# Attention on eight cores: Q heads streamed in chunks among the key blocks, and the output projection and norm of one row block placed between the attention tiles of the next

## The diff under test

The attention half of the kernel is laid out anew.

- The first four Q heads are computed as `xTown` and the first weight chunk arrive in six pieces; the other twelve heads have 512 KB chunks of their own, and alternate with K/V blocks 0 to 5. x for the K/V blocks goes through three buffers, loaded by the queue of SyncE instead of GpSimd's.
- V is computed with x as the stationary operand, 64 matmuls of 128 columns a block, so that it comes out untransposed. K/V blocks 6 and 7 are computed between the 16 attention steps of row block 0.
- The tile loop runs over unit borders with a lag of two steps. `beside(k, t)` puts work of row block k-1 between the steps of row block k: 64 output matmuls into bank 6, the add and statistics, the norm (now one VectorE instruction that writes x1tm) and four groups of transposes. Score banks go from four to three.
- The output weights have four buffers, all loaded during attention. Row blocks 6 and 7 finish in a short tail around the start of the feed-forward part.
- In the feed-forward part the PSUM banks are renumbered, and `hin` is read from HBM in 64 loads of 256 KB instead of 128 of 128 KB.

```diff
         def score_bank(n):
-            return (0, 1, 6, 7)[n % 4]
+            return (0, 1, 7)[n % 3]
...
+        def steps(k):
+            return 16 * (k + 1)
+        def kv_at(blk, v, i):
+            t = 1 + 7 * (blk - 6) + 3 * v
+            return t + (3 * i // 64 if v else 3 * i // 16)
+        def o_at(k, i):
+            if k < J - 1:
+                return 6 + i * (steps(k) - 18) // 64
+            return 6 + i * (steps(k) - 8) // 48 if i < 48 else steps(k)
...
+        def norm_at(k):
+            return steps(k) - 7
+        def xt_at(k, c4):
+            return steps(k) - 5 + c4
...
+            def k_mm(blk, c):
+                m = mm(pb[k_bank(blk)][:], wkB[:, c * 128:c * 128 + 128],
+                       xtb[blk % 3][:, c * 512:c * 512 + 512], c == 0, c == DC - 1)
+                if c == DC - 1:
+                    m.then_inc(tK, 1)
+            def v_mm(blk, i):
+                kt, c = i // 16, i % 16
+                m = mm(pb[v_bank(blk)][:, kt * 128:kt * 128 + 128],
+                       xtb[blk % 3][:, c * 512 + kt * 128:c * 512 + kt * 128 + 128],
+                       wvB[:, c * 128:c * 128 + 128], c == 0, c == DC - 1)
+                if i == 63:
+                    m.then_inc(tV, 1)
...
+                    k_mm(blk, c)
+                for i in range(64):
+                    v_mm(blk, i)
+            for i, (c0, c1) in enumerate(pieces):
+                e.wait_ge(dXT[i], 16)
+                e.wait_ge(dWQ0[i], 16)
+                for c in range(c0, c1):
+                    for h in range(4):
                         for th in range(2):
-                            m = mm(pb[bset + th][:],
-                                   wqb[sl][:, c * 512 + ot * 128:c * 512 + ot * 128 + 128],
+                            m = mm(pb[q_bank(h) + th][:],
+                                   wq0[:, c * 512 + h * 128:c * 512 + h * 128 + 128],
                                    xTown[:, c * 1024 + th * 512:c * 1024 + th * 512 + 512],
                                    c == 0, c == DC - 1)
...
+                        if c == DC - 1:
+                            m.then_inc(tQ, 1)
+            for h in (4, 5, 6):
+                q_head(h)
+            for blk in range(4):
+                kv_block(blk)
+                q_head(7 + blk)
+            q_head(11)
+            kv_block(4)
+            for h in (12, 13, 14, 15):
+                q_head(h)
+            kv_block(5)
...
+            def o_mm(k, i, bank):
+                oc, h = i // 16, i % 16
+                if i == 0:
+                    e.wait_ge(vAT, NG * (k + 1))
+                if h == 0 and k == 0:
+                    e.wait_ge(dWO[oc], 16)
+                m = mm(pb[bank][:], attnT[k % 2][:, h * 128:h * 128 + 128],
+                       woB[oc][:, h * 512:h * 512 + 512], h == 0, h == HN - 1)
+                if h == HN - 1:
+                    m.then_inc(tO, 1)
+            def x1_turn(k, c4, bank):
+                if c4 == 0:
+                    e.wait_ge(vNM, k + 1)
+                for ci in range(4):
+                    c = c4 * 4 + ci
+                    m = mm(pb[bank][:, ci * 128:ci * 128 + 128], x1tm[:, c * 128:c * 128 + 128], IDN,
+                           True, True)
+                m.then_inc(tXT, 1)
+            def beside(k, t):
+                if k == 0:
+                    for blk in (6, 7):
+                        for c in range(16):
+                            if kv_at(blk, 0, c) == t:
+                                if c == 0:
+                                    e.wait_ge(dXTB[blk % 3], 48)
+                                    if blk == 6:
+                                        e.wait_ge(sK, 6)
+                                    else:
+                                        e.wait_ge(vV, 7)
+                                k_mm(blk, c)
+                        for i in range(64):
+                            if kv_at(blk, 1, i) == t:
+                                if i == 0:
+                                    e.wait_ge(sK, blk + 1)
+                                v_mm(blk, i)
+                    return
+                for i in range(64):
+                    if o_at(k, i) == t:
+                        if i == 0 and k == 1:
+                            e.wait_ge(vV, 8)
+                        elif i == 0:
+                            e.wait_ge(vXT, 4 * (k - 1))
+                        elif i % 16 == 0:
+                            e.wait_ge(vO, 4 * (k - 1) + i // 16)
+                        o_mm(k - 1, i, 6)
+                for c4 in range(4):
+                    if k < J - 1 and xt_at(k, c4) == t:
+                        if c4 == 0:
+                            e.wait_ge(vO, 4 * k)
+                        else:
+                            e.wait_ge(vXT, 4 * (k - 1) + c4)
+                        x1_turn(k - 1, c4, 6)
+            e.wait_ge(dCB, 16)
+            e.wait_ge(vInit, 2)
+            e.wait_ge(sQ, 16)
+            e.wait_ge(vQ, 16)
             for k in range(J):
                 for g in range(NG):
                     u = k * NG + g
...
+                    for it in range(4 * (k + 1)):
+                        nn = n_exp(k, g) + it
+                        if g == 0 and it == 0:
+                            e.wait_ge(sK, k + 1)
+                        if nn == 2:
+                            e.wait_ge(vV, 6)
+                        if nn >= 3:
+                            e.wait_ge(sE, nn - 2)
                         cs = cols(k, it)
                         mm(heads(pb[score_bank(nn)])[:, :, cs], kT[:, it * 128:it * 128 + 128],
...
+                           qT4[:, k, 4 * g:4 * g + 4, cs], True, True).then_inc(tQK, 1)
+                        if nn >= 2:
+                            av(*tiles[nn - 2])
                         if it == 3 and u > 0:
                             turn(u - 1)
-                    av(ntile - 2)
-                    av(ntile - 1)
+                        beside(k, 4 * (k + 1) * g + it)
+            av(*tiles[NT - 2])
+            av(*tiles[NT - 1])
+            beside(J - 1, steps(J - 1))
             turn(NU - 1)
-            def x1_turn(k):
...
+            for i in range(64):
+                oc = i // 16
+                bank = (0, 1, 7, 6)[oc]
+                if i == 48:
+                    for c4 in range(4):
+                        x1_turn(6, c4, 2 + c4)
+                    e.wait_ge(vO, 28)
+                o_mm(7, i, bank)
...
             def turned(u):
                 k, g = u // NG, u % NG
-                if u == 0:
-                    e.wait_ge(tQ, 16)
                 e.wait_ge(tAT, u + 1)
...
+                if k >= 2:
+                    e.wait_ge(tO, 4 * (k - 1))
+                e.tensor_copy(attnT[k % 2][:, g * 512:g * 512 + 512],
+                              pb[av_bank(u)][:]).then_inc(vAT, 1)
+            def o_out(k, oc, bank):
+                r = R[:, k * 2048 + oc * 512:k * 2048 + oc * 512 + 512]
+                st = row_stats(k)
+                if oc == 0:
+                    e.wait_ge(pBO, 4 if k < 2 else 16)
+                e.wait_ge(tO, 4 * k + oc + 1)
+                e.tensor_add(r, pb[bank][:], r).then_inc(vO, 1)
+                e.wait_ge(vO, 4 * k + oc + 1)
+                e.bn_stats(st[:, oc * 6:oc * 6 + 6], r).then_inc(vBN, 1)
+                if oc == 3:
+                    e.wait_ge(vBN, 4 * k + 4)
+                    e.bn_aggr(st[:, 24:26], st[:, 0:24]).then_inc(vAggr, 1)
+            def norm(k):
+                st = row_stats(k)
+                e.wait_ge(sRs, k + 1)
+                e.wait_ge(tXT, 4 * k)
+                e.tensor_scalar(x1tm, R[:, k * 2048:k * 2048 + 2048], st[:, 24:25], st[:, 27:28],
+                                op0=ALU.subtract, op1=ALU.mult).then_inc(vNM, 1)
+            def x1_turned(k, c4, bank):
+                e.wait_ge(tXT, 4 * k + c4 + 1)
+                e.tensor_copy(x1T4[:, k, c4 * 4:c4 * 4 + 4, :], heads(pb[bank])).then_inc(vXT, 1)
+            def beside(k, t):
+                if k == 0:
+                    for blk in (6, 7):
+                        if kv_at(blk, 1, 63) == t:
+                            v_out(blk)
+                    return
+                for oc in range(4):
+                    if o_at(k, 16 * oc + 15) == t:
+                        o_out(k - 1, oc, 6)
+                if k < J - 1 and norm_at(k) == t:
+                    norm(k - 1)
+                for c4 in range(4):
+                    if k < J - 1 and xt_at(k, c4) == t:
+                        x1_turned(k - 1, c4, 6)
             e.wait_ge(dMask, 16)
             mask3 = maskP.rearrange("p (h x) -> p h x", h=4)
             for k in range(J):
                 for g in range(NG):
                     u = k * NG + g
...
+                        nn = n_exp(k, g) + it
+                        if it >= 4 * k:
+                            q4 = it - 4 * k
+                            e.wait_ge(tQK, nn + 1)
```

(206 more changed lines are left out.)

373 lines of the change are left out of this document (108 added, 265 removed).

## The computation

```python
q = (x @ Wq.T + bq).reshape(B, T, 16, 128).transpose(0, 2, 1, 3)
k = x @ Wk.T + bk
v = x @ Wv.T + bv
mask = pos[None, :] < pos[:, None]
scores = jnp.where(mask, einsum('bhtd,bsd->bhts', q, k) * scale, -1e30)
attn = softmax(scores) * row_valid
out = einsum('bhts,bsd->bhtd', attn, v) ... @ Wo.T + bo
x = layernorm(x + out)
hidden = fwht(silu(x @ W1.T) * (x @ W3.T))
x = layernorm(x + hidden @ W2.T)
```

## Where the time went without the edit

| what | before |
|---|---|
| median of 3 runs | 2133.92 us (2131.15 to 2137.06) |
| the profiled execution | 2131.87 us |
| span of its slowest core, and of all cores | 2130.3 us, 2120.9 to 2130.3 us |
| PE busy | 1993.7 us, 94% of the span |
| ACT busy | 538.9 us, 25% |
| DVE busy | 334.7 us, 16% |
| POOL busy | 208.1 us, 10% |
| granted TensorE clock, mean | 0.985 to 0.987 |
| HBM read and written | 199.40 MB and 25.17 MB |

### One profiled run, no edit

One profiled execution on the slowest core, in us unless ns is written; L12 is line 12 of the kernel. 1 busy time (PEld: TensorE's weight loads), 2 busy tenths in 40 slices (PEclk: granted clock), 3 DMA queues, 4 the chain that ended last, 5 costly groups with the idle time before them and its releaser, 6 DMA issues.

```text
span 2130.3 us, 32066 instructions; the slowest of 8 cores (2120.9 to 2130.3 us)
## 1 busy us (share of the span) xinstructions
PE 1993.7 (94%) x10848; PEld 950.5 (45%) x10848; DVE 334.7 (16%) x634; ACT 538.9 (25%) x1043; POOL 208.1 (10%) x304
## 2 busy tenths in 40 slices
PE   3879888999899799999999999999999999999997
PEld 1334455555544344444444444444444444444443
DVE  0000232212134301010101010100001310042001
ACT  1111378888802311111111111111111200031001
POOL 1000060000000300000000000000003700020000
PEclk9889999999999999999999999999999999999999
DMA  7623400000030133332332233233323954475543
GB/s 220 198 85 133 158 2 2 2 2 2 2 119 0 43 98 98 98 89 87 98 97 89 87 99 97 89 112 99 97 86 112 324 191 151 153 235 164 151 153 134
DMA packets 89605, 226.67 MB, mean 106 GB/s; under 512 B 11376, under 2 KB 28016, under 8 KB 86640
## 3 DMA queue, kind: packets, MB, share of 16 engines
q0 software_dynamic: 31680, 130.04, 19.5%
q1 hardware_dynamic: 57776, 94.57, 13.9%
HBM read 199.40 MB, written 25.17 MB: 105 GB/s over the span
## 4 chain that ended last, share of the span: by engine, by line
PE 89%; ACT 3%; DMA 3%; issue 2%; DVE 2%; ACTq 0%; POOL 0%; DVEq 0%; POOLq 0%
PE PS L260 89%; ACT GA L695 2%; DMA GA<-XBT 2%; DVE PS L533 1%; DMA GA<-WQS 0%; DMA GA<-HIDD 0%; DVE LNS L569 0%; DVE GA L567 0%; ACT GA L655 0%; DVE LNS L608 0%; ACT GA L704 0%; DVE GA L606 0%; ACT LNS L711 0%; ACT LNS L751 0%; DVE GA L595 0%
## 5 line engine op out<-in xcount | busy, mean ns | idle before, releaser
L260 PE MATMUL PS<-GA 128*128 128x512 bf16 (+2 forms) x10304 | 1961.1, 344 | 90.3 <-ACT GA L695 41.3
L260 PEld LDWEIGHTS PS<-GA 128*128 128x128 bf16 x10304 | 907.7, 98 | 1093.0 <-issue 221.9
L695 ACT ACTIVATE GA<-PS 128x512 bf16<-128x512 f32 (+1 forms) x576 | 279.0, 561 | 61.6 <-DVE PS L533 31.4
L734 ACT ACTIVATE GA<-PS 128x512 f32<-128x512 f32 x128 | 76.4, 597 | 765.6 <-PE PS L260 765.6
L590 DVE TENSOR_TENSOR GA<-GA,PS 128x512 bf16<-128x512 f32 x128 | 88.0, 687 | 816.3 <-PE PS L260 816.3
L745 ACT CAST GA<-PS 128x512 bf16<-128x512 f32 x64 | 37.0, 584 | 255.7 <-PE PS L260 255.7
L260 PE MATMUL PS<-GA,CB 128*128 128x512 bf16 x256 | 96.1, 379 | 1.6 <-DMA GA<-HIDD 1.1
L813 POOL DMA_DIRECT2D GA<-W1S x62 | 32.8, 530 | 610.4 <-PE PS L260 610.4
L829 POOL DMA_DIRECT2D GA<-HIDD x128 | 68.1, 538 | 222.3 <-PE PS L260 201.5
L533 DVE TENSOR_TENSOR PS<-PS,GA 128x128 f32<-128x128 f32 x128 | 36.9, 298 | 304.5 <-PE PS L260 300.6
L728 ACT ACTIVATE GA<-PS 128x512 bf16<-128x512 f32 x128 | 75.8, 593 | 0.6 <-PE PS L260 0.6
(11 more groups left out here) (43 smaller groups left out, 226.2 us busy)
## 6 DMA issues: line engine op xcount, KB each, us to landing
GA<-W2S SPq DMA_DIRECT2D x256, 256.0 KB, 2.9
GA<-W1S POOLq DMA_DIRECT2D x64, 512.0 KB, 4.1
GA<-W3S POOLq DMA_DIRECT2D x64, 512.0 KB, 3.7
GA<-XBT POOLq DMA_DIRECT2D x8, 2048.0 KB, 11.7
HIDD<-GA SPq DMA_DIRECT2D x128, 128.0 KB, 3.4
GA<-HIDD POOLq DMA_DIRECT2D x128, 128.0 KB, 9.6
GA<-WQS POOLq DMA_DIRECT2D x4, 2048.0 KB, 10.3
GA<-WOS POOLq DMA_DIRECT2D x4, 2048.0 KB, 11.0
```

The costliest lines, as they stand in the source:

```text
L260: return e.matmul(out, lhsT, rhs, start=start, stop=stop, skip_group_check=True)
L695: e.activation(heads(p_tile(k, g, it))[:, :, cs], heads(pb[score_bank(nn)])[:, :, cs], AF.Exp, scale=SC).then_inc(sE, 1)
L734: e.activation(silu[n % 2], pb[g_bank(n)][:], AF.Silu).then_inc(sSil, 1)
```

## On the chip

The edit saved 4.8% of the run time.

The changed kernel takes 2032.14 us (median of 4 runs) against 2134.91 us for the kernel before beside it: a ratio of 0.952 with a 95% interval of 0.9501 to 0.9538, 99 to 107 us less.

What follows compares the result with a forecast made beforehand. TensorE was taken to bound the kernel throughout; 144 us lost before, less 6 for V and 72 lost after, gave 66, taken as 74 for overlaps: 2060 us, 8 in 10 between 2032 and 2088.

Steps and rivals of the forecast that it cites:

- sum of 66: Whole kernel: 144 us lost before, less 6 for V and 72 still lost after; taken as 74 for overlapping stalls.
- The start: Before the first matmul: TensorE starts at 31.8 us; after, first pieces near 8 us, load-paced heads, 12 us lost.
- The key blocks: Eight K/V blocks with transposes and an 8.8 us load wait: 95 us for about 59 of matmuls; about 5 lost after.
- a full step of 0.505 us: Attention: one 0.22 us matmul and four short ones of 0.071 us; 448 full steps take 226 us.
- 76 (56 and 20): Losses before: 56 us in attention, 239.7 to 585.2 us with 289 needed; 20 in output projection and norm.
- 55 (49 and 6): Losses after: 49 us from output results, norms and transposing among attention steps, 6 in the tail before the feed-forward part.
- The price of direct V: K/V blocks: V in short matmuls costs 4.5 us a block instead of 3.5, plus 8 in all, less 2 of transposes.
- the prediction had 17: Losses after, up to the sixth key block: 12 us at the start and about 5 for key blocks among heads.
- The stalls between the steps: Attention after: 1 us on each of 28 output results, 3 on each norm and transposing, 28 + 21 = 49 us.
- 6 for the tail: Work left after attention, before the feed-forward part: 6 us lost in the changed kernel.
- The way to the other side: Attention: full VectorE stalls, 119 us in place of 49, late residual 10 more; 158 eats the 144, 2148 us; slower 0.03.

## Afterwards

### Why the prediction held, and where its sizes were off

The prediction was 2060 us with a range of 2032 to 2088, faster with a chance of 0.95. The kernel came out at 2032.14 us, which lies inside the range by less than its own runs differ: that it is inside is luck. The direction and the places were right, and 103 us were gained where 74 were forecast, of which 8 had been added to the sum of 66 for overlaps that no row priced.

**Main cause.** The change took away time in which TensorE stood or ran at half its clock, not work: before the feed-forward part 96.8 us of TensorE's time went away, 65.9 of them up to the end of row block 0 and 30.9 behind it. Two things did most of it. The loads no longer hold TensorE: it starts at 4.2 us instead of 31.8, and the key blocks have heads between them under which the next loads run. And the output matmuls stand one by one between the attention steps, where they fill the time in which TensorE stood for mask and exp; the same matmuls in bursts cost 26 us more.

**The start: right in kind.** The prediction had 32 us of idle time turn into 12. With the first 6 MB loaded in one piece, and all else as in the changed kernel, the time was 2047.91 us, 16 us more. That is less than the 22.5 us by which the first matmul moves, since the early heads are paced by their pieces anyway.

**The key blocks: the gain right, one reason only half.** The prediction counted 36 us lost among the blocks and put them to transposes and a load. The transposes were what the trace showed, but not what held the stage: V computed directly, alone on the kernel before, gave a ratio of 0.9999, because the transposes had run while the next x was loaded, and waits of 4.2 to 5.9 us for x appeared in their place. With the heads computed first and the blocks in a row the changed kernel took 2047.92 us, 16 us more, though for another wait than expected: the residual of row block 0 came late behind the bunched loads. In that run the key blocks themselves waited only 1.9 us for x, so with direct V and three buffers filled ahead the blocks did not need the alternation; it paid by spreading the loads. No run has the three buffers, the new order or the other loading queue alone.

**What a full attention step waits for: missed.** The prediction had TensorE bound the kernel throughout, and took a full step of 0.505 us, one long matmul and four short ones, as TensorE's work. In the kernel before, ScalarE sets the pace there. 24 of its exps, in the same unit of the last row block, stand back to back without any idle time, 0.50 us each (the first line; the second is the changed kernel):

```profile
532.03 12.05 ACT L695 ACTIVATE GA<-PS 128x512 bf16<-128x512 f32 x24
```

```profile
573.33 13.48 ACT L851 ACTIVATE GA<-PS 128x512 bf16<-128x512 f32 x24 [0.52 <-PE PS L306]
```

The starts of the matmuls in the two traces show the rest. Before, a step comes every 0.49 to 0.50 us, its four value matmuls start 0.056 us apart, and the first of them starts 0.267 us after the long matmul, which alone takes 0.216: some 0.05 us a step are lost. They stand in no list of waits, since the modelled ends of the matmuls cover them. In the changed kernel most steps without an output matmul take 0.443 us. So 448 full steps are about 199 us of work and not 226. Counting all matmuls between the end of Q and the first Hadamard matmul at the pace at which they follow each other when nothing is waited for, about 120 us were lost there before and 81 after, where the prediction had 76 (56 and 20) and 55 (49 and 6). This is an estimate from the counts of the matmuls in the two traces. Both losses were put too low, the one before by more, and the gain so at 21 us instead of 39.

**The price of direct V: too high.** The prediction took 0.071 us for a short matmul from those same steps, and so 8 us for the short form. In the changed kernel 480 long matmuls and 384 short ones run from 42.5 to 167.8 us; at 0.2157 us for a long one, 125.3 - 103.5 = 21.8 us are left, 0.057 for a short one. A block's V costs 3.65 us against 3.45, 1.6 us in all. With that the work up to the end of the sixth block is 153 us, and 15 of the 167.8 were lost; the prediction had 17. That first part, with the 14 us of the two blocks put off added, gained 239.7 - 167.8 - 14.2 = 57.7 us, where the prediction's terms give 45.

**The stalls between the steps: about right in sum, not in parts.** The prediction charged 1 us for each of 28 output results and 3 us for each of seven norms with transposes, 49 in all, and 6 for the tail. The trace after shows waits of 12.1 us for the adds and 11.2 for norm and transposed copies (10.0 and 1.2), 23.3 together: 0.4 us for a result, 1.6 for a norm. In the later row blocks a step or more stands between the last matmul of a chunk and the first of the next, which would hide that much of the add; this is read from the order of the work and was not tried. In return 16.4 us of exp waits and 10.5 for divisions are left, which the prediction had filled altogether, so that the waits shown come to 50 us again; what else of the 81 was lost is in no wait that shows. That the 49 fit this sum is luck. Between the end of row block 0 and the feed-forward part 30.9 us were gained. In row block 0 itself the two key blocks between the steps filled some 8 of 11 us of waits that the prediction did not count apart: before, it took 258.6 - 239.7 = 18.9 us for about 7.7 of matmuls, and after 192.7 - 167.8 = 24.9 for 21.9.

**That it was the filling.** Two other readings were open: that the loop no longer drains at the 32 unit ends, or that the output projection gained just by being moved. With the lag run over the borders alone, the kernel before gained 9 us; with the drain put back, the changed kernel lost 8. So the borders are worth 8 to 9 us. With the same output matmuls in bursts of 16 at the step where each chunk ends, it lost 26 us (2058.15 us): a unit (four heads of one row block) of the last row block then costs 17.26 us beside its output matmuls, against 16.15 with them spread, 17.49 in the kernel before, and 17.23 there with the lag over the borders.

**The clock: not in the sum.** The stage of the key blocks had a mean granted clock of 0.88 before, and 1.00 after. 32 long matmuls took 8.7 to 9.5 us there in five of the eight blocks, four of them at a granted clock of 0.74 to 0.81, and 7.07 in the other three, at 1.00: the array went back and forth between its levels of 1.2 and 2.4 GHz as it waited and worked. The prediction had these microseconds in its 36 without naming them. In the run with the heads first, the clock fell to a mean of 0.67 around the wait of 14.7 us, and the first 17 matmuls after it took 4.37 us, against 2.56 for the same 17 in the changed kernel. The Trainium skill, "TensorE: Matmul & The Clock Gate", section "Part 1: The HAM clock gate", says that the array's clock has one level for an idle and one, twice as high, for a busy array; by that rule a long wait also slows what follows it, and the trace agrees.

**The way to the other side** (every VectorE item stalls the chain in full, 119 us in place of 49, and a late residual holds row block 1 for 10 more) did not come: the adds, the norms and the transposed copies cost 23.3 us of waits. Its second half is real, though: it is what the run with heads first ran into.

### What to carry to other kernels

Where TensorE waits for another engine in a loop, put the independent matmuls of the next or previous stage one by one between the steps of that loop; the same matmuls in bursts give back 26 of the 103 us here. Before an instruction is priced from the length of a step, see which engine has no idle time in that step: the 0.505 us here were ScalarE's. Before a compute step is made cheaper, see whether it runs while a load is under way: if so, its gain comes back as a load wait, until there is other work to run under the load. After reordering work, look at what stands behind the bunched loads in a DMA queue: here a load issued 2.5 us later landed 17.7 us later.

### What was unexpected of the hardware

- 128-column matmuls with a fresh stationary operand each ran at 0.057 us in the V blocks, and the value matmuls of 129 columns start 0.056 us apart in the attention steps as well. The 0.072 us each that the step of 0.505 us gives are not theirs: the rest is the wait for the exp.
- TensorE can lose a tenth of a step without a line of idle time in the profile: PE counts as busy through the 13.2 us of 131 matmuls of a unit in the kernel before, while it is ScalarE that has no idle time.
- The norm on VectorE, one f32 operand from SBUF to a bf16 result in SBUF, took 1344 ns for 2048 columns, where 512 columns out of PSUM took 691 ns, four times as many in under twice the time. From the trace after, groups of VectorE (shapes, count, busy, mean ns, idle before):

```profile
L684 DVE CAST GA<-PS 128x512 bf16<-128x512 f32 x26 | 17.9, 691 | 11.0 <-PE PS L306 10.9
L679 DVE TENSOR_SCALAR GA<-GA,LNS 128x2048 bf16<-128x2048 f32 x8 | 10.8, 1344 | 7.4 <-ACT LNS L826 7.4
```

The Trainium skill, "VectorE: DVE Perf Modes", section "Mode 2×_2P", says that an operation with a single tensor source gets twice the rate also for fp32 when it stays in SBUF; the 1344 ns agree, with 0.66 ns a column against 1.35 for the copy out of PSUM. ScalarE had needed 2094 ns for the same norm in the kernel before. It may be part of why the norm's stall was put too high.
